# Packing the keys and queries of two pairs into adjacent columns before PE applies the stored state

## The diff under test

Ahead of its matmuls, each duo's 512 columns are copied from `KQ` to adjacent places, by ACT for even duos (into `gm4`, which is not in use yet in this stage) and by the vector engine for odd ones (into `PD`, likewise). PE reads the copies. Each of the two engines has one such buffer: it fills it for duo i + 2 when PE has done duo i, and then evicts duo i. PE waits for the copy of a duo before its matmuls.

```diff
-    st_out=(QUADS, 0), apply_done=(0, DUOS), applied_act=(0, DUOS // 2), applied_vec=(0, DUOS // 2))
+    st_out=(QUADS, 0), apply_done=(0, DUOS), applied_act=(0, DUOS // 2), packed_act=(0, DUOS // 2), packed_vec=(0, DUOS // 2), applied_vec=(0, DUOS // 2))
...
                 if i >= 4:
                     wait("applied_vec" if i % 2 else "applied_act", (i - 4) // 2 + 1)
+                wait("packed_vec" if i % 2 else "packed_act", i // 2 + 1)
                 for k in range(2):
-                    p_ = 2 * i + k
-                    mm = pe.matmul(bank[4 + i % 4][:, 256 * k:256 * k + 256].rearrange("p (k t) -> p k t", k=2),
-                                   ST[:, p_, :], KQ[:, :, :, p_], start=True, stop=True, skip_group_check=True)
+                    mm = pe.matmul(bank[4 + i % 4][:, 256 * k:256 * k + 256], ST[:, 2 * i + k, :],
+                                   packed(i)[:, 256 * k:256 * k + 256], start=True, stop=True, skip_group_check=True)
                 mm.then_inc(q["apply_done"], 1)
...
         if ch:
             wait("tots_ready", 1)
+            wait("kq_ready", HG)
+            wait("silu_done", 3 * HG)
+            act.copy(unpacked(0), duo(0)).then_inc(q["packed_act"], 1)
             for i in range(0, DUOS, 2):
                 wait("apply_done", i + 1)
+                if i + 2 < DUOS:
+                    act.copy(unpacked(i + 2), duo(i + 2)).then_inc(q["packed_act"], 1)
                 act.copy(state_place(i), state_part(i)).then_inc(q["applied_act"], 1)
...
+    def packed(i):
+
+        return PD[:, 0:4, :].rearrange("p i f -> p (i f)") if i % 2 else gm4[:, :, :].rearrange("p i f -> p (i f)")
+
+    def unpacked(i):
+
+        return packed(i).rearrange("p (b k t) -> p b k t", b=2, k=2)
+
+    def duo(i):
+
+        return KQ[:, :, :, 2 * i:2 * i + 2].rearrange("p k t b -> p b k t")
...
         if ch:
             wait("tots_ready", 1)
+            wait("kq_ready", HG)
+            wait("silu_done", 3 * HG)
+            dve.tensor_copy(unpacked(1), duo(1)).then_inc(q["packed_vec"], 1)
             for i in range(1, DUOS, 2):
                 wait("apply_done", i + 1)
+                if i + 2 < DUOS:
+                    dve.tensor_copy(unpacked(i + 2), duo(i + 2)).then_inc(q["packed_vec"], 1)
                 dve.tensor_copy(state_place(i), state_part(i)).then_inc(q["applied_vec"], 1)
             wait("applied_act", DUOS // 2)
```

## The program it belongs to

```python
def step(St, inp):
    kt, qt, vt, at, bt = inp
    Sk = jnp.einsum('bhij,bhj->bhi', St, kt)
    err = Sk - vt
    Sn = at[..., None] * St - (bt[..., None] * err)[..., None] * kt[:, :, None, :]
    ot = jnp.einsum('bhij,bhj->bhi', Sn, qt)
    return (Sn, ot)
...
x = _layernorm(x + _L0_attn_ref(x, L0_attn_Wq, ...), axis=-1)
```

## Where the time went without the edit

| what | value |
|---|---|
| median of 3 runs | 2033.32 us (2026.71 to 2034.2) |
| the profiled execution, its span | 2040.91 us, 2039.1 us |
| PE busy | 1516.6 us, 74% of the span |
| PE weight loads busy | 906.3 us, 44% |
| vector engine (DVE) busy | 1417.8 us, 70% |
| ACT busy | 763.1 us, 37% |
| GpSimd (POOL) busy | 710.9 us, 35% |
| mean granted clock of PE | 0.87 of full speed |

### Profiler output for the unedited kernel

The page is one execution under the profiler, slowest core; times in us unless marked ns, Lnnn a source line. Parts: engine busy times, 40 slices in busy tenths (PEclk is TensorE's granted clock), DMA queues, the critical chain, the costliest instruction groups (busy, mean ns, idle before and its releaser), DMA issues.

```text
span 2039.1 us, 19323 instructions
## 1 busy us (share of the span) xinstructions
PE 1516.6 (74%) x4902; PEld 906.3 (44%) x4902; DVE 1417.8 (70%) x3052; ACT 763.1 (37%) x1829; POOL 710.9 (35%) x1213
## 2 busy tenths in 40 slices
PE   6758878787777877886688778877778777727744
PEld 2235555653345555452455556533445554402222
DVE  5877678528577778358675875285787784589977
ACT  4623322346422322356233223464223224356533
POOL 0354354103154354103543541031643541016513
PEclk9879888899888988898788888998889899759977
DMA  3100000011000000021000000110000000200000
GB/s 125 37 16 1 1 1 0 1 42 62 21 1 1 1 1 0 1 72 52 1 1 1 0 1 1 42 62 21 1 1 1 1 1 0 78 0 0 1 0 21
DMA packets 11579, 34.06 MB, mean 17 GB/s; under 512 B 1864, under 2 KB 5328, under 8 KB 10448
## 3 DMA queue, kind: packets, MB, share of 16 engines
q1 hardware_dynamic: 11472, 32.84, 4.8%
HBM read 31.78 MB, written 1.05 MB: 16 GB/s over the span
## 4 chain that ended last, share of the span: by engine, by line
PE 43%; DVE 36%; issue 11%; ACT 8%; DMA 1%; POOL 1%; DVEq 0%; SPq 0%; POOLq 0%; ACTq 0%
PE psum L490 8%; PE psum L431 8%; DVE V L827 8%; DVE m_h L1525 3%; DVE PD L904 3%; PE psum L612 3%; DVE W L908 3%; PE psum L409 3%; PE psum L384 2%; PE psum L593 2%; PE psum L438 2%; DVE RP L957 2%; PE psum L456 2%; DVE psum L1520 2%; PE psum L508 2%
## 5 line engine op out<-in xcount | busy, mean ns | idle before, releaser
L431 PE MATMUL psum<-KQ,K 128*128 128x256 f32 x640 | 296.7, 582 | 5.4 <-ACT scr L702 3.0
L827 DVE SCALAR_TENSOR_TENSOR V<-V,vec 128x512 f32<-128x512 f32 x288 | 241.8, 848 | 70.5 <-ACT V L675 63.5
L490 PE MATMUL psum<-scr,VT 128*128 128x128 f32 (+3 forms) x768 | 202.4, 374 | 93.1 <-issue 45.8
L384 PE MATMUL psum<-xT,wall 128*128 128x512 f32 x512 | 248.5, 632 | 27.1 <-ACT A L662 17.2
L431 PEld LDWEIGHTS psum<-KQ,K 128*128 128x128 f32 x640 | 165.4, 286 | 86.1 <-ACT scr L702 31.5
L490 PEld LDWEIGHTS psum<-scr,VT 128*128 128x128 f32 x768 | 125.5, 214 | 153.6 <-issue 103.7
L384 PEld LDWEIGHTS psum<-xT,wall 128*128 128x128 f32 x512 | 101.3, 202 | 158.7 <-issue 101.9
L713 ACT COPY VT<-psum 128x128 f32<-128x128 f32 x320 | 78.7, 270 | 221.1 <-PE psum L456 220.2
L957 DVE TENSOR_TENSOR RP<-RP,psum 128x128 f32<-128x128 f32 (+3 forms) x312 | 115.8, 402 | 65.2 <-PE psum L490 60.1
L456 PE MATMUL psum<-cst,V 128*128 128x128 f32 x320 | 89.3, 310 | 88.6 <-DVE V L914 48.2
L702 ACT ACTIVATE scr<-psum,cst 128x64 f32<-128x64 f32 (+1 forms) x384 | 103.6, 378 | 97.8 <-PE psum L431 97.8
(11 more groups left out here) (223 smaller groups left out, 3090.0 us busy)
## 6 DMA issues: line engine op xcount, KB each, us to landing
wall<-in_wall SPq DMA_DIRECT2D x32, 512.0 KB, 3.7
wall<-in_wg SPq DMA_DIRECT2D x4, 1024.0 KB, 4.7
wall<-in_wo SPq DMA_DIRECT2D x4, 1024.0 KB, 4.8
x<-in_x SPq DMA_DIRECT2D x1, 1024.0 KB, 5.7
V<-in_xT SPq DMA_DIRECT2D x1, 1024.0 KB, 7.3
f_w<-in_w1T SPq DMA_DIRECT2D x1, 1024.0 KB, 5.7
f_w<-in_w2T SPq DMA_DIRECT2D x1, 1024.0 KB, 7.8
f_w<-in_w3T SPq DMA_DIRECT2D x1, 1024.0 KB, 10.2
```

Of the source, the lines that this page charges most:

```text
L384: mm = pe.matmul(PJ[j % 4][:, :], wall[:, hl % HALF, mat, kt, :], xc[:, kt, :], start=(kt == 0), stop=(kt == KT - 1))
L431: pe.matmul(out, kk, qq, start=True, stop=True).then_inc(q["gram_done"], 1)
L490: pe.matmul(out, VT[:, s % RV, :], rhs, start=True, stop=True, skip_group_check=True)\
L827: ins = dve.scalar_tensor_tensor(out=cv[i % 2], in0=raw[i % 2][:, B * k:B * k + CW], scalar=vec[:, g, hl, TAPS * mat + k:TAPS * mat + k + ...
```

## Timing with the edit

Run time went down by 0.71%.

The kernel takes 2019.88 us (median of 4 runs, 2019.02 to 2021.69) against 2031.99 us for the kernel before (4 runs, 2026.71 to 2034.2): ratio 0.9929, 95% interval 0.9906 to 0.9952, about 12 us faster.

The account below looks back on a forecast made before the run. PE alone was taken to bound line 409's stage, 28.04 us in two rounds. Eight cycles (16 us), first copy (0.7) and slow start (2) make about 18.7, saving 9.4 each, 19 together: 2014 us expected, range 2005 to 2024.

Parts of the forecast that it names:

- the 19 us that the sum promised: Whole kernel: line 409's stretch falls from 28 to about 18.7 us in each of two rounds, saving 19 us altogether.
- Adjacent columns halve PE's work: Line 409's matmuls: 438 ns each reading columns 128 bytes apart, 225 to 258 ns each reading adjacent ones.
- Copy, matmuls and hand-over in a row set the cycle: Line 409's stage: one engine's cycle is copy 0.65 us, four matmuls 0.9 to 1.0, hand-over about 0.4, some 2.0 us.
- ACT's copy, priced at 0.6 to 0.7 us: Packing copies, 16 per round, eight on each engine: each priced by the nearest rows at 0.6 to 0.7 us.
- the first copy: Start of line 409's stage in each round: the first packing copy is exposed and adds 0.7 us.
- The slow start: Start of line 409's matmuls after an idle 12 us: adjacent columns feel it, about 2 us more per round.
- The strongest way to the other side: Line 409: granted clock stays low, matmuls keep some 430 ns, exposed copies add, about 2038 us; slower at all: 0.04.

## Review

### Why the prediction was right, and where its sum was off

The forecast was 2014 us, within 2005 to 2024, and faster by over 0.5%. The measured 2019.88 us lies in the range and on the side of faster, but of the 19 us that the sum promised 12 to 13 came. The gain comes from PE reading adjacent columns, with instructions 216 ns apart once the granted clock has risen, where those that read columns 128 bytes apart were 433 ns apart throughout. What is missing from the forecast is for the most part ACT's packing copy, which took 1.09 us where 0.65 was in the sum.

- **Adjacent columns halve PE's work: right, and the main cause of the gain.** The sum took 225 to 258 ns for an instruction of 256 adjacent columns where columns 128 bytes apart took 438 on average over the stretch. With nothing copied at all they ran 216 ns apart, new weights included, and the whole stretch took 16.95 us instead of 28.04. With the copies kept but PE reading the old places the stretch was 28.04 us to the hundredth: no part of the gain comes from the waits or the copies.
- **Copy, matmuls and hand-over in a row set the cycle: right.** The forecast had each engine's one buffer refilled only when PE has read it, so that a cycle of two duos is the sum of these three. The cycle was 2.36 us with ACT's copy at 1.09 us, 1.91 to 1.96 us with it at 0.62, and 1.73 us with no copies. A second buffer for ACT, which would take its copy out of this row, was not run.
- **ACT's copy, priced at 0.6 to 0.7 us: the term that was mis-sized.** It took 1.09 us (the first of a round 1.17). I had priced it by the nearest rows, evictions of 512 numbers in 0.59 us by ACT and 0.69 us by the vector engine. ACT's eviction reads single numbers in turn from two blocks of PSUM and writes runs of two to SBUF; the copy reads one number at a time, 128 bytes apart, from SBUF. For the vector engine the price was right (0.63 to 0.79 us). For ACT it was low by 0.4 to 0.5 us. The cycle became copy 1.09, matmuls 1.12 and hand-over 0.15, so 2.36 us instead of the 2.0 of the sum. It is luck that the rest of the cycle came out so near: the matmuls took 1.12 us where 0.9 to 1.0 were expected, and the hand-over 0.15 where 0.4 was guessed. The slow copy stands in the chain of waits six times a round, which at 0.36 us makes 2.2 us, and the first copy adds 0.5 us (1.17 against 0.7). The two rounds that apply a state saved 6.6 and 6.2 us, 2.8 and 3.2 us less than the 9.4 each that the sum had.
- **That the slow copy is most of the missing part was shown by giving ACT adjacent columns to read.** Its copy then took 0.62 us, and the stretch fell from 20.19 and 20.55 us to 17.73 and 16.99 us. About 1.2 us of this, an estimate from the granted clock, belong to a shorter slow start in the second round; some 2.4 us a round belong to the copy. The time of that kernel, 2013.65 us, was near the forecast, but it is a single run, and runs of the kernel before beside it went from 2027.25 to 2039.8 us, so this nearness shows little.
- **What makes ACT's copy slow is single scattered places in SBUF, on either side.** Reading runs of two, 128 bytes apart, and writing adjacent it took 0.64 us; reading adjacent and writing single numbers in turn to two blocks it took 1.09 us; reading runs of two and writing to two blocks likewise 1.09 us, and that kernel, 2016.64 us, was not clearly quicker than the change. Single numbers in turn from two blocks of PSUM, as the eviction reads them, did not slow ACT (0.59 us). The Trainium skill says in "Advanced Engine Details and Errata", section "Memory Cachelines", that SBUF works in lines of 16 bytes and that at least two hits on a line are needed for full speed. PE (433 against 216 ns) and ACT's reads (1.09 us single, 0.64 us in twos) agree with it. The vector engine's copy of single numbers 128 bytes apart took 0.66 us, and no run gave it adjacent ones to copy, so whether it pays is not shown.
- **The slow start: right, somewhat larger.** The sum allowed 2 us for it. PE comes out of 13 us without work and in the first 3.5 us of the stretch the granted clock was 0.50, the lower of its two levels; eight instructions went by in that time, about 430 ns each. In the kernel without copies the stretch was 16.95 us where 64 x 0.216 = 13.8 us would have done: 3.1 us.
- **The strongest way to the other side did not come about.** It was that gaps between the copies would leave the granted clock low. From 539.3 us to 556.0 us the granted clock was 0.97, though PE waited 0.40 us in every cycle of 2.36 us.

Granted clock of the kernel after in the start and the rest of the stretch (window, length, busy us and instructions of PE, PEld, DVE, ACT and POOL, granted clock, DMA share, GB/s):

```profile
535.80:539.30 3.50, 3.49 (x8) 2.80 (x9) 0.00 (x0) 1.40 (x2) 0.00 (x0) 0.50 0.00 0
539.30:556.00 16.70, 14.26 (x57) 10.36 (x55) 8.99 (x14) 10.28 (x14) 4.05 (x7) 0.97 0.00 0
```

### What to carry to other kernels

Where PE reads columns that do not lie side by side, compare its time per column with a line that reads adjacent ones. Here packing paid although every column is read by only one matmul, because the copying engines were idle. Price a packing copy by a row with the same steps on both of its sides, the same memories and the same engine: the eviction, of the same size but out of PSUM and into runs of two, was wrong by nearly a factor of two for ACT and right for the vector engine. When a copy refills the buffer that the matmul has just read, its time adds to the matmul's in the cycle, so where the matmuls take the buffers of two copying engines in turn, the slower engine sets the pace for both.

### What the runs showed of the hardware

- ACT copied 512 columns of 32-bit numbers in 0.62 us with adjacent places, 0.64 us reading runs of two that lie 128 bytes apart, and 1.09 us with single places on the reading or the writing side; single places on the writing side with runs of two on the reading side cost no more than that (1.09 us).
- The vector engine's copy of 512 numbers took 0.66 us (median) reading single ones 128 bytes apart. This is not shown to be its full speed: elsewhere in the same kernel it multiplied 1024 adjacent numbers by a constant in 0.69 us (groups by form: count, busy us, mean ns, idle before).

```profile
L1515 DVE TENSOR_SCALAR m_s<-m_e 128x1024 f32<-128x1024 f32 x2 | 1.4, 685 | 0.0
```

- PE reading columns 128 bytes apart did not feel the granted clock: in the kernel before, the starts in the trace lie 433 ns apart from the second instruction on, both in the first 4.85 us of the stretch, at a granted clock of 0.50, and in the 23.2 us behind, at 1.00. Adjacent columns took 427 ns at 0.50 and 216 at full clock, so packing gained nothing until the clock had risen. The two windows of the kernel before:

```profile
535.15:540.00 4.85, 4.84 (x11) 3.57 (x12) 0.69 (x1) 0.59 (x1) 0.00 (x0) 0.50 0.00 0
540.00:563.20 23.20, 23.20 (x54) 10.74 (x52) 4.16 (x6) 4.17 (x7) 3.22 (x7) 1.00 0.00 0
```
